# Routed mixture-of-experts tiles on one core: transposes and splitting of the next tile's x moved within a tile's step

## The edit

In each step, TensorE transposes x of tile t+1 before the second half of the w1 and w3 products instead of behind it. ScalarE copies xr_hi of tile t+1 before it copies h1 of tile t, and VectorE makes xr_lo of tile t+1 before the product of tile t. Nothing is added or taken away, and the waits of each instruction are the same.

```diff
@@ TensorE, tile_step
-                if not fixed or t < TILES:
-                    hidden(xr_hi[k], xr_lo[k], slot_at, *hbank[k],
-                           chunks=range(KC // 2, KC)).then_inc(s["d_h"], 1)
                 if not fixed or t + 1 < TILES:
                     load_t(t + 1, 1 - k)
+                if not fixed or t < TILES:
+                    hidden(xr_hi[k], xr_lo[k], slot_at, *hbank[k],
+                           chunks=range(KC // 2, KC)).then_inc(s["d_h"], 1)
@@ ScalarE, tile_step
-                if not fixed or t < TILES:
-                    act.wait_ge(s["d_h"], t + 1)
-                    copy(h1[k][:, :], [bank[4], bank[0]][k][:, 0:H]).then_inc(s["d_h1"], 1)
                 if not fixed or t + 1 < TILES:
                     hidden_needs = act.value_load(tab_need[0:1, bass.ds(t + 1, 1)], min_val=1,
                                                   max_val=NE + 1)
...
                     copy(xr_hi[1 - k][:, :], bank[3 - k][:, :]).then_inc(s["xr_hi_s"], 1)
+                if not fixed or t < TILES:
+                    act.wait_ge(s["d_h"], t + 1)
+                    copy(h1[k][:, :], [bank[4], bank[0]][k][:, 0:H]).then_inc(s["d_h1"], 1)
@@ VectorE, tile_step
+                if not fixed or t + 1 < TILES:
+                    low_rows(t + 1, 1 - k)
                 if not fixed or t < TILES:
                     dve.wait_ge(s["d_h1"], t + 1)
                     v.tensor_tensor(h1[k][:, :], h1[k][:, :], [bank[5], bank[1]][k][:, 0:H],
                                     ALU.mult).then_inc(s["d_prod"], 1)
-                if not fixed or t + 1 < TILES:
-                    low_rows(t + 1, 1 - k)
```

More of the change, by code:

```diff
@@ L1039, in tile_step @@
                     hidden_t(h3[1 - k], bank[6]).then_inc(s["d_t"], 1)
+                if not fixed or t + 1 < TILES:
+                    load_t(t + 1, 1 - k)
                 if not fixed or t < TILES:
@@ L1042, in tile_step @@
                            chunks=range(KC // 2, KC)).then_inc(s["d_h"], 1)
-                if not fixed or t + 1 < TILES:
-                    load_t(t + 1, 1 - k)
                 if not fixed or t >= 1:
```

## The program it belongs to

```python
logits = jnp.einsum('ed,btd->bte', gate_w, x)
scores = jax.nn.sigmoid(logits) + gate_b
weights, indices = jax.lax.top_k(scores, 4)           # 16 experts, 4 for each token
weights = weights / weights.sum(-1, keepdims=True)
shared_out = jax.nn.silu(x @ w1_shared) * (x @ w3_shared) @ w2_shared
h1 = jnp.einsum('btd,edc->btec', x, w1_routed)
h2 = jnp.einsum('btd,edc->btec', x, w3_routed)
h3 = jax.nn.silu(h1 * h2)
experts_out = jnp.einsum('btec,ecd->bted', h3, w2_routed)
routed_out = jnp.einsum('bted,bte->btd', experts_out, router_probs)
```

## Baseline

| | us |
|---|---|
| median of 3 runs (912.56 to 913.78) | 913.25 |
| the traced execution | 911.14 |
| its span | 909.4 |
| TensorE matmuls busy in the span | 787.8 (87%) |
| VectorE busy | 453.4 (50%) |
| ScalarE busy | 285.7 (31%) |
| GpSimd busy | 505.7 (56%) |

### Its profile

One profiled execution on the slowest core, in us unless ns is written; L12 is line 12 of the kernel. 1 busy time (PEld: TensorE's weight loads), 2 busy tenths in 40 slices (PEclk: granted clock), 3 DMA queues, 4 the chain that ended last, 5 costly groups with the idle time before them and its releaser, 6 DMA issues.

```text
span 909.4 us, 16740 instructions
## 1 busy us (share of the span) xinstructions
PE 787.8 (87%) x4484; PEld 684.9 (75%) x4485; DVE 453.4 (50%) x916; ACT 285.7 (31%) x572; POOL 505.7 (56%) x361
## 2 busy tenths in 40 slices
PE   4455869888995979999999999998899999999991
PEld 3233667666774869998998998997789998888891
DVE  5886868897867553334333333333233333333331
ACT  1426537456351112222222222222132232222220
POOL 1744075083278670250786751776870587978782
PEclk9776969998998979999999999999899999999997
DMA  7448176189133433352566454464552469779999
GB/s 256 152 134 287 47 286 240 56 318 388 38 153 111 183 111 101 93 166 70 153 188 179 147 150 127 142 196 130 162 188 81 126 191 197 164 164 210 215 188 266
DMA packets 68858, 153.54 MB, mean 169 GB/s; under 512 B 6720, under 2 KB 8768, under 8 KB 68832
## 3 DMA queue, kind: packets, MB, share of 16 engines
q0 software_dynamic: 24400, 70.86, 30.0%
q1 hardware_dynamic: 33920, 61.13, 20.7%
q10 hardware_dynamic: 10512, 21.23, 6.4%
HBM read 85.43 MB, written 67.76 MB: 168 GB/s over the span
## 4 chain that ended last, share of the span: by engine, by line
PE 59%; DVE 12%; POOL 12%; DMA 4%; ACT 4%; issue 4%; ACTq 2%; POOLq 0%; SPq 0%; DVEq 0%
PE bank L600 32%; PE bank L617 14%; POOL ring_lo L436 4%; DMA wa<-in_ctx_dram 3%; PE bank L1013 3%; PE bank L608 3%; POOL acc L570 3%; PE bank L625 2%; PE bank L710 2%; POOL dispatched L474 2%; DVE amax L1454 2%; POOL ring_hi L434 2%; PE bank L728 1%; ACTq L1163 1%; DVE xa L1447 1%
## 5 line engine op out<-in xcount | busy, mean ns | idle before, releaser
L600 PE MATMUL bank<-ring_hi,xr_hi 128*128 x632 | 170.4, 351 | 16.3 <-DVE xr_lo L1917 16.3
L600 PE MATMUL bank<-ring_lo,xr_hi 128*128 x632 | 156.2, 329 | 0.0
L600 PE MATMUL bank<-ring_hi,xr_lo 128*128 x632 | 155.8, 328 | 0.0
L434 POOL CAST ring_hi<-raw 128x1408 fp32r<-128x1408 f32 x34 | 47.0, 1382 | 169.6 <-PE bank L600 158.6
L600 PEld LDWEIGHTS bank<-ring_hi,xr_hi 128*128 128x128 f32 x632 | 107.1, 193 | 40.3 <-issue 40.2
L1069 ACT ACTIVATE ht_hi<-bank 128x384 fp32r<-128x384 f32 x95 | 46.7, 492 | 281.1 <-PE bank L608 281.1
L1926 DVE TENSOR_TENSOR ht_lo<-bank,ht_hi 128x384 fp32r<-128x384 f32 x79 | 44.1, 558 | 170.7 <-ACT ht_hi L1069 170.6
L617 PE MATMUL bank<-ring_hi,ht_hi 112*128 (+3 forms) x285 | 120.4, 422 | 3.6 <-DVE ht_lo L1926 1.3
L600 PEld LDWEIGHTS bank<-ring_lo,xr_hi 128*128 128x128 f32 x632 | 113.6, 192 | 0.0
L600 PEld LDWEIGHTS bank<-ring_hi,xr_lo 128*128 128x128 f32 x632 | 113.5, 192 | 0.0
L570 POOL DMA_INDIRECT acc<-expert_out,out_row x64 | 99.6, 1556 | 24.7 <-issue 24.7
(11 more groups left out here) (181 smaller groups left out, 1295.9 us busy)
## 6 DMA issues: line engine op xcount, KB each, us to landing
raw<-in_L_ffn_w_routed_dram POOLq DMA_DIRECT2D x32, 704.0 KB, 4.9
x_in<-dispatched SPq DMA_DIRECT2D x79, 264.0 KB, 2.9
expert_out<-zero_rows ACTq DMA_DIRECT2D x9, 2304.0 KB, 19.2
expert_out<-y_out SPq DMA_DIRECT2D x79, 256.0 KB, 2.9
raw<-in_L_ffn_w_routed_dram POOLq DMA_DIRECT2D x16, 448.0 KB
dispatched<-zero_rows SPq DMA_DIRECT2D x1, 4224.0 KB, 27.6
acc<-in_x_dram SPq DMA_DIRECT2D x4, 1024.0 KB, 11.4
wa<-in_fside_BxS2xS_dram SPq DMA_DIRECT2D x4, 1024.0 KB, 6.7
```

The source lines that it names most:

```text
L434: g.tensor_copy(hi, raw13[:, :, m, :]).then_inc(s[rounded], 1)
L600: last = mm(outs[m], half[:, c * P:(c + 1) * P], ring13(w, slot_at, c, m), start=(c == 0 and half is x_hi and w is ring13_hi), stop=(c == ...
```

## Timing with the edit

Faster: a run takes 0.88% less time than it did.

The kernel after takes 904.14 (median of 5 runs, 901.99 to 906.36) against 913.15 of the kernel before (5 runs, 911.47 to 913.78): a ratio of 0.9912, with a 95% interval of 0.989 to 0.9934. The traced execution of after is 906.36 with a span of 903.6. The part of the program ahead of the routed tiles, which no change here touches, differs by up to 6 between traced executions, so traces are compared from the first split of the first refill on (GpSimd, L434): 321.56 before, 323.60 after.

What follows compares the result with a forecast made beforehand. It took TensorE, waiting for xr_lo at each tile's start, as the bound, with DMA engines full in the last stretch. 5.3 + 0.4 - 0.9 + 1.6 = 6.4 off the median 913.25 gave 906.8, range 903.0 to 912.8.

Steps and rivals of the forecast that it cites:

- The inner range of 905.5 to 910: Time for this mechanism alone, with 0.06 to 0.11 gained a tile and 0.5 to 2.1 at the end.
- What bounds the kernel: Routed tiles: TensorE end to end, each tile starting when xr_lo lets it, 0.13 to 0.14 or 0.23 to 0.24 behind.
- Transposes earlier, xr_hi and xr_lo ahead of h: Routed tiles: the wait for xr_lo falls away, 0.11 a tile, 5.3 over 48 tiles; joining seven transposes costs nothing.
- The lower bound of 0: Gain a tile if TensorE's register load and loop branch end just behind xr_lo's present time.
- h, prod and silu later: ScalarE and VectorE: the later h work stays hidden before the next tile's transpose of h, with 2.2 of slack.
- d_h later: d_h comes after four transposes, so GpSimd's refill starts 0.44 later at each of two hand-overs: a cost of 0.9.
- The first tile: First routed tile, where VectorE is late: xr_lo goes ahead of the product, 0.4 gained.
- The eight tiles between the hand-overs: Tiles between 652.4 and 714.1, where TensorE alone sets the pace: 0.11 gained a tile, less 0.44 for d_h.
- The last stretch: Last twelve tiles: full DMA engines are the floor, so only the hole before the output stores is gained, 1.6.
- the rival that gave the stretch to TensorE: Last stretch: TensorE's tiles set the end, so 5.9 stands in place of 1.6, giving 902.5; chance 0.13.
- the prediction's own sign of being wrong: At the end: an end that moves by as much as TensorE's would show that the DMA was no floor.
- The clock: Seven transposes in a row lower TensorE's clock: 1.4 a tile, 920.8 if in one tile of six; chance 0.07.

Runs made afterwards that it cites:

- e1: The kernel before with TensorE's part alone: x transposes before the second half, ScalarE and VectorE in the old order; 941.42, ratio 1.0307.
- e3: The kernel before with only two register loads moved: ScalarE's ahead of its wait for d_h, VectorE's ahead of its wait for h1; 903.32, ratio 0.9901.
- e4: The kernel after with SyncE's wait for the last results' stores moved behind the output stores; 902.91, ratio 0.9892.
- e5: The kernel after with GpSimd's last weight refill put ahead of its first round of gathers; 901.37, ratio 0.9876.
- e8: e5 with the three low-part subtractions of GpSimd's last refill cut to part of their columns, the rest not computed; 895.81, ratio 0.9822.
- e6: e3 with e4's edit: the kernel before with register loads early and output stores not held for the last results' stores; 902.35, ratio 0.9889.
- e7: e6 with e5's edit: GpSimd's last refill also ahead of its first gathers; 900.21, ratio 0.9868.
- e2: The kernel before with ScalarE's and VectorE's parts alone: xr_hi ahead of h1, xr_lo ahead of the product, TensorE's order kept; 903.46, ratio 0.989.

## Review

### Why the prediction was right, and where it wasn't

The forecast was 906.8 with 903.0 to 912.8; the time is 904.14. From the first refill on, the trace gained 7.84 where the sum was 6.4. Two misses of opposite sign cancel in part, which is luck: the stretch between the hand-overs gave 0.4 less than forecast, the last one 2.1 more. The inner range of 905.5 to 910 doesn't come out of its own bounds; they give 906.3 to 910.3.

*What bounds the kernel: right.* The wait for xr_lo set the pace of every tile. After, the load of the first weights follows the w2 product with nothing between; in e1, which makes xr_lo later, the tiles lengthen with it. The 0.1 between the two kinds of tile goes with the loop: the load follows xr_lo by 0.23 in the tiles that open a pair of the loop, and by 0.13 to 0.14 in all others, the written-out ones too (kernel before).

*Transposes earlier, xr_hi and xr_lo ahead of h: right in size.* 0.104 a tile over the 40 tiles to hand-over 1 (4.16) against 0.11. To join seven transposes cost nothing at the full clock: 0.33 + 0.44, and a half of 1.94 behind them. The lower bound of 0 falls: TensorE's register load and branch are hidden. The Trainium skill's queue of 64 ("TensorE: Matmul & The Clock Gate", section "Architectural detail: the array is 16× 32×32, not 1× 128×128") agrees with that; no run here shows its depth. But the reason that I gave for the lateness, that transpose, copy and subtraction take as long as the nine matmuls, was not the whole: e3 shows that with the register load out of that chain the same order is in time.

*h, prod and silu later: right.* 2.47 of slack against 2.2 worked out.

*d_h later: right at the first hand-over.* From the first product of tile 2 to GpSimd's first split at hand-over 1 it takes 275.22 to 275.24 in the four kernels with TensorE's new order (after, e4, e5, e8), 274.67 to 274.69 in e3, e6 and e7 and 274.85 in e2, all with the old one: 0.4 to 0.6, forecast 0.44. The stretch between the hand-overs differs by up to 1.5 between kernels whose tiles are alike, so there the second 0.44 is read within its tile: from the tile's first matmul to GpSimd's split it takes 4.73 before and 5.10 after at hand-over 2, as at hand-over 1 (4.73 and 5.11).

*The first tile: right*, 0.45 against 0.4; 0.17 of it was lost in the tile behind, part of which ran at the lower clock.

*The eight tiles between the hand-overs: mis-sized.* They were to give 0.9 less the 0.44 of d_h and gave 0.04. The sum had no term for the restart behind the stall at 650, and the tile there took 0.39 more. Windows over that tile (columns as at the third stall) in before, after, e2 and e4:

```profile
652.51:661.62 9.11, 9.11 (x41) 8.38 (x41) 2.41 (x5) 1.95 (x4) 7.60 (x6) 0.73 0.65 204
650.40:659.90 9.50, 9.50 (x40) 9.01 (x41) 2.84 (x6) 2.55 (x5) 7.99 (x6) 0.70 0.66 210
648.24:657.83 9.59, 9.59 (x41) 9.09 (x41) 2.74 (x6) 1.94 (x4) 8.07 (x6) 0.68 0.67 205
649.24:657.42 8.18, 8.18 (x40) 7.74 (x41) 2.85 (x6) 2.55 (x5) 6.75 (x5) 0.82 0.62 187
```

The longest, e2, has the transposes in their old place, and the shortest, e4, in the new one. So the transposes at 0.85 in place of 0.44 are not shown to be the cause. The tile's time goes with its granted clock, 0.68 to 0.82, and that differs also between after and e4, whose tiles ahead of the stall are alike. This is also most of why e4 and e6 are short between the hand-overs. The rows to see by that a restart costs something were there: the half behind a pause at a granted clock of 0.56.

*The last stretch: the step that failed.* I gave it 1.6, the hole in the DMA share, and it gave 3.7, by another way. I took a DMA share of 1.09 while GpSimd issued nothing for a backlog of gathers that sets the end. That very window, 859.5 to 862.4, is GpSimd's pause ahead of its fourth round: its next gather started at 862.45 after 2.94 idle. It stood there for the store of a result, which took 5.8 to land. With TensorE's tiles earlier, the store went out earlier; the pause shrank by 2.4, and the last gather came 2.3 earlier. What ends the span in both kernels is the hold: the output stores begin when the last result's store has landed, 3.72 earlier after hand-over 2, and the end came 3.73 earlier. That is the path of the rival that gave the stretch to TensorE, and the prediction's own sign of being wrong: an end that moves by as much as TensorE's. The rival's size, 5.9, was wrong too: TensorE's twelve tiles gained 4.16, since 1.6 went to the restart at the lower clock. And past that GpSimd's chain stood ready as the next bound, 0.2 behind by e4; e5 and e8 show it as the one that binds once TensorE is earlier.

*The clock: the rival didn't come.* The granted clock is 1.00 over 270 us with seven transposes in each tile. By the Trainium skill ("TensorE: Matmul & The Clock Gate", section "Part 4: PE-mode transpose") a transpose doesn't count as busy time for the clock the way a product does; seven of them, 0.77 in a tile of 6.75, didn't lower the clock here. The clock cost something elsewhere, through a stall that grew from 0.98 to 4.7.

What stays open: how the loop adds the 0.1 in the tiles that open a pair, why the clock comes back sooner behind the stall in some traces than in others, and why the output stores of e4 land late beside the last gathers.

### What to carry to other kernels

Where an engine waits a little in every step, look on the engine ahead of it for register loads that stand between a wait and the instruction that another engine needs: to read the register ahead of the wait gave as much here as reordering three engines. When a step is shortened, ask at each stall what its refill then does: a stall whose end is set elsewhere grows by what was gained, and here the work behind the longer stall ran at the lower clock. A DMA share near 1 in a window is no bound until the trace shows what the issuing engine was standing for. And where the end of a program waits for a semaphore, ask which engine's last work raises it: here the output stores waited for TensorE's last result, which the chain of the computing engines didn't show.

### What the runs showed of the hardware

- ScalarE's register load ahead of xr_hi took 0.28 + 0.15 in the middle of the run and 0.82 + 0.15 beside the gathers (chain of waits, ACTq L1371).
- Four transposes took 0.44 at the full clock and 0.85 behind a stall; the first half behind a stall of 4.7 took 3.54 at a granted clock of 0.53, behind one of 0.98 it took 2.05 at 1.00.
- Within a round GpSimd issued a gather every 1.85 to 1.88 in all kernels, also at a DMA share of 1.04 and 205 GB/s (855.20 to 858.09 in after); e8 ended the same gathers 6.2 earlier.
- The store of a result took 2.9 to land in the median between 330 and 620 and 5.9 between 800 and 880, beside the gathers (kernel before, L321).
- Sixteen output stores took 9.96 to issue, and from the first one's issue to the end of the span it took 12.7, wherever the hold ended behind the last gather's issue (before, after, e2, e3, e8).
